# Router products of the two unmixed branch outputs beside the gate, and a mix per sample on three engines

**Profile.** One profiled execution on the slowest core, in us unless ns is written; L12 is line 12 of the kernel. 1 busy time (PEld: TensorE's weight loads), 2 busy tenths in 40 slices (PEclk: granted clock), 3 DMA queues, 4 the chain that ended last, 5 costly groups with the idle time before them and its releaser, 6 DMA issues. The chain is left out here.

```text
span 1610.2 us, 30596 instructions
## 1 busy us (share of the span) xinstructions
PE 1463.3 (91%) x10597; PEld 1306.3 (81%) x10597; DVE 915.8 (57%) x1788; ACT 673.1 (42%) x1393; POOL 637.0 (40%) x483
## 2 busy tenths in 40 slices
PE   5899999999699999999649999899996899899987
PEld 4799989998698989999638888788884688777776
DVE  5544445442788887444576776567764322367635
ACT  4355555563666665333223343334332211233354
POOL 3444455444777773100224444445543200122223
PEclk9899999998899999999569999999996999999978
DMA  6233444337344442000354444453336000021001
GB/s 223 72 116 111 136 145 144 106 125 281 131 159 168 170 171 81 2 1 2 133 213 121 126 126 126 125 129 58 55 44 181 5 1 1 18 72 30 2 8 47
DMA packets 99955, 159.54 MB, mean 99 GB/s; under 512 B 20745, under 2 KB 70482, under 8 KB 98782
## 3 DMA queue, kind: packets, MB, share of 16 engines
q1 hardware_dynamic: 86174, 138.67, 24.9%
q0 software_dynamic: 13632, 18.91, 7.1%
HBM read 116.42 MB, written 41.13 MB: 98 GB/s over the span
## 5 line engine op out<-in xcount | busy, mean ns | idle before, releaser
L1328 POOL DMA_INDIRECT m_sums<-x_y,m_ids x71 | 115.4, 1626 | 181.9 <-DMA m_sums<-x_y,m_ids 101.6
L931 DVE TENSOR_TENSOR hl<-hf,hh 128x256 fp32r<-128x256 f32 x152 | 127.0, 835 | 0.2
L742 PE MATMUL bank<-ring,x_hi 128*128 x284 | 119.1, 419 | 6.8 <-DVE x_lo L1516 6.8
L965 DVE TENSOR_TENSOR hf<-bank,ge 128x256 f32<-128x256 f32 x152 | 64.0, 421 | 104.5 <-ACT ge L907 102.9
L907 ACT ACTIVATE ge<-bank 128x256 f32<-128x256 f32 x152 | 58.2, 383 | 152.0 <-PE bank L744 151.9
L397 POOL TENSOR_TENSOR e_lo<-e_raw,e_hi 128x512 fp32r<-128x512 f32 x48 | 60.5, 1286 | 145.4 <-ACT e_hi L617 145.4
L743 PE MATMUL bank<-ring,x_hi 128*128 x284 | 112.5, 396 | 0.0
L744 PE MATMUL bank<-ring,x_lo 128*128 x284 | 112.4, 396 | 0.0
L375 POOL TENSOR_TENSOR qk<-rc,rs 128x512 f32<-128x512 f32 x64 | 81.1, 1278 | 68.2 <-DVE rs L682 67.0
L742 PE MATMUL bank<-xgh,w0h 128*128 128x256 f32 x304 | 87.9, 289 | 19.6 <-DVE xgl L978 12.2
L1465 ACT ACTIVATE x_hi<-bank 128x256 fp32r<-128x256 f32 x71 | 27.2, 384 | 187.5 <-PE bank L1409 179.2
(11 more groups left out here) (390 smaller groups left out, 4514.6 us busy)
## 6 DMA issues: line engine op xcount, KB each, us to landing
ring<-m_split SPq DMA_DIRECT2D x8, 3072.0 KB, 11.0
m_split<-e_hi SPq DMA_DIRECT2D x48, 256.0 KB, 3.4
m_split<-e_lo SPq DMA_DIRECT2D x48, 256.0 KB, 3.7
w0s<-in_c_Wi SPq DMA_DIRECT2D x11, 1024.0 KB, 7.4
w1s<-in_c_Wi SPq DMA_DIRECT2D x11, 1024.0 KB, 6.8
w2s<-in_c_Wo SPq DMA_DIRECT2D x11, 1024.0 KB, 5.6
wsub<-in_c_wT SPq DMA_DIRECT2D x32, 256.0 KB, 3.1
e_raw<-in_m_guT SPq DMA_DIRECT2D x32, 256.0 KB, 4.3
```

The lines of the kernel that those rows point to most:

```text
L742: pe.matmul(out, w[0], x[0], start=start, stop=False)
L931: dve.tensor_tensor(hl[m % LAG][:, :], hf[m % 2][:, :], hh[m % LAG][:, :].bitcast(F32), ALU.subtract).then_inc(b_hl, 1)
L965: dve.tensor_tensor(hf[f % 2][:, :], banks[2 + f % 2][:, 0:SW], ge[f % 2][:, :], ALU.mult).then_inc(b_hf, 1)
L1328: pool.indirect_dma_start(scr[3], bass.IndirectOffsetOnAxis(ap=ids[:, b:b + 1], axis=0), y[b % YB][:, :], None, bounds_check=N + P - 1, co ...
```

**Starting point.**

| what | value |
| --- | --- |
| median time | 1616.66 us |
| the profiled execution's own time | 1612.02 us |
| its span | 1610.2 us |
| first and last operation of `mix` in the trace | 767.67 and 803.82 us |
| first VectorE operation of the routing | 804.43 us |
| TensorE busy, whole span | 91% |
| mean granted TensorE clock, whole span | 0.946 |
| one GpSimd product of 128x512, beside VectorE's add of 128x512 | 1.42 and 1.42 us |
| ScalarE copy of two tiles of rows, 128x512 | 0.60 us |
| last mixed chunk done | 795.45 us |

**Computes.**

```python
# expert_out, share_out: [32, 64, 256]
gate_in = concatenate([expert_out[:, 0], share_out[:, 0]], axis=-1)
weights = softmax(relu(gate_in @ g0) @ g1, axis=-1)         # [32, 2]
h = expert_out * weights[:, 0] + share_out * weights[:, 1]  # per sample
logits = h @ router_weight.T + router_bias                  # [2048, 8]
topk_logits, topk_idx = top_k(logits, 4)
# the rows of h then go to their experts; (up + 1.0) * gate * ... inside them
```

**Modification.** The router products no longer read the mix. TensorE multiplies both branch outputs by the router weights, `eo` into one bank and `sT` into another: two tiles between the two gate products, the other fourteen behind the second one, and all of them ahead of the first transpose. VectorE later scales the two sets of logits by `z` and adds them and the bias in four small operations.

The mix is made in place: ScalarE scales `eo` for samples 0 to 15 one by one, GpSimd for samples 16 to 31 in four products of 128x512, and VectorE makes one fused multiply-add per sample into `sT`. Each scaling waits until the router products of its tokens have been made. The bias add (`+ 1`) goes behind the gate's rectifier on VectorE, the bias transpose behind the first group of row transposes, and its copy behind the first row copy.

```diff
 TensorE
-                pe.wait_ge(g_bias_plus, 1)
-                pe.transpose(banks[6][0:EM * 2 * JT, 0:P], gub[:, :], ident[:, :]).then_inc(g_bias_ready, 1)
+                def logits(bank, x, t):
+                    at = slice(t * P, (t + 1) * P)
+                    for k in range(KT):
+                        mm = pe.matmul(bank[:, t * EM:(t + 1) * EM], x[:, k, at], rw[:, k, :], start=k == 0, stop=k == KT - 1)
+                    return mm
+
+                def logits_of(t):
+                    logits(banks[4], eo, t)
+                    logits(banks[7], sT, t).then_inc(g_l, 1)
...
                 mm.then_inc(g_pe, 1)
+                for t in range(2):
+                    logits_of(t)
                 pe.wait_ge(g_step, 2)
...
                 mm.then_inc(g_pe, 1)
+                for t in range(2, PAIRS):
+                    logits_of(t)
                 for u in range(U):
-                    pe.wait_ge(g_h, KT * (u // 2) + KT)
+                    pe.wait_ge(g_h, 4 * (u + 1))
                     wait(pe, g_row, u - 1)
...
                     mm.then_inc(g_rows, 1)
-                    for t in range(2):
-                        at = slice((2 * u + t) * P, (2 * u + t + 1) * P)
-                        for k in range(KT):
-                            mm = pe.matmul(banks[4][:, (2 * u + t) * EM:(2 * u + t + 1) * EM], sT[:, k, at], rw[:, k, :],
-                                           start=k == 0, stop=k == KT - 1)
-                mm.then_inc(g_l, 1)
+                    if u == 0:
+                        pe.wait_ge(g_bias_plus, 1)
+                        pe.transpose(banks[6][0:EM * 2 * JT, 0:P], gub[:, :], ident[:, :]).then_inc(g_bias_ready, 1)
 GpSimd
                 pool.wait_ge(g_step, 8)
-                for m in range(M):
-                    wait(pool, g_h, m - 1)
-                    w = bcast(z[:, 0, (m // KT) * BS:(m // KT + 1) * BS], 2, S)
-                    pool.tensor_tensor(by(ew[m % 2][:, :]), by(part(eo, m)), w, ALU.mult).then_inc(g_ew, 1)
+                for q in range(ON_ACT // BS, NTB):
+                    pool.wait_ge(g_l, (q + 1) * (TB // P))
+                    for k in range(KT):
+                        at = by(eo[:, k, q * TB:(q + 1) * TB])
+                        pool.tensor_tensor(at, at, bcast(z[:, 0, q * BS:(q + 1) * BS], 2, S), ALU.mult).then_inc(g_sw, 1)
 ScalarE
+                act.wait_ge(g_step, 8)
+                for b in range(ON_ACT):
+                    act.wait_ge(g_l, b // 2 + 1)
+                    act.activation(of(eo, b), of(eo, b), ACT.Copy, scale=z[:, 0, b:b + 1]).then_inc(g_ew, 1)
                 for u in range(U):
+                    if u == 1:
+                        act.wait_ge(g_bias_ready, 1)
+                        act.activation(bt[:, :], banks[6][0:EM * 2 * JT, 0:P], ACT.Copy).then_inc(g_bias, 1)
                     act.wait_ge(g_rows, u + 1)
 VectorE
-                for m in range(M):
-                    s = part(sT, m)
-                    w = bcast(z[:, 1, (m // KT) * BS:(m // KT + 1) * BS], 2, S)
-                    dve.tensor_tensor(by(s), by(s), w, ALU.mult).then_inc(g_sw, 1)
-                    dve.wait_ge(g_sw, m + 1)
-                    dve.wait_ge(g_ew, m + 1)
-                    dve.tensor_tensor(s, ew[m % 2][:, :], s, ALU.add).then_inc(g_h, 1)
+                for r in range(2):
+                    last = dve.tensor_copy(zt[r * S:(r + 1) * S, :, :], z[r * S:(r + 1) * S, :, r:B:2])
+                last.then_inc(g_step, 1)
+                for b in range(B):
+                    if b < ON_ACT:
+                        dve.wait_ge(g_ew, b + 1)
+                    else:
+                        dve.wait_ge(g_sw, KT * ((b - ON_ACT) // BS + 1))
+                    dve.scalar_tensor_tensor(of(sT, b), of(sT, b), z[:, 1, b:b + 1], of(eo, b), ALU.mult, ALU.add).then_inc(g_h, 1)
+                dve.wait_ge(g_step, 9)
                 dve.wait_ge(g_rb, 16)
-                dve.wait_ge(g_l, 1)
-                dve.tensor_tensor(lg[:, :, :], banks[4][:, 0:PAIRS * EM].rearrange("p (t e) -> p t e", e=EM),
-                                  bcast(rb[:, :], 1, PAIRS), ALU.add).then_inc(g_done, 1)
+                dve.wait_ge(g_l, PAIRS)
+                of_e, of_s = (k[:, 0:PAIRS * EM].rearrange("p (t e) -> p t e", e=EM) for k in (banks[4], banks[7]))
+                dve.tensor_tensor(lg[:, :, :], of_e, bcast(zt[:, 0, :], 2, EM), ALU.mult)
+                dve.tensor_tensor(ls[:, :, :], of_s, bcast(zt[:, 1, :], 2, EM), ALU.mult).then_inc(g_step, 1)
+                dve.wait_ge(g_step, 10)
+                dve.tensor_tensor(lg[:, :, :], lg[:, :, :], ls[:, :, :], ALU.add).then_inc(g_step, 1)
+                dve.wait_ge(g_step, 11)
+                dve.tensor_tensor(lg[:, :, :], lg[:, :, :], bcast(rb[:, :], 1, PAIRS), ALU.add).then_inc(g_done, 1)
```

More of the change, by code:

```diff
@@ L1006, in mix @@
         rb = sb("rb", [P, EM])
-        ew = [sb(f"ew{k}", [P, TB]) for k in range(2)]
+        zt = sb("z_of_tokens", [P, 2, PAIRS])
+        ls = sb("lg_shared", [P, PAIRS, EM])
         wrap = sb("m_wrap", [P, EM])
@@ L1012, in mix @@
         g_step, g_pe, g_ew, g_sw, g_h, g_rows, g_row, g_l, g_rb, g_done = (sem(n) for n in (
-            "g_gate_step", "g_gate_products", "g_expert_weighed", "g_shared_weighed", "g_mixed",
+            "g_gate_step", "g_gate_products", "g_expert_weighed", "g_expert_weighed_late", "g_mixed",
             "g_rows_ready", "g_rows_copied", "g_logits_ready", "g_router_bias_in", "g_logits_done"))
@@ L1018, in mix, with of @@
         BS = TB // S
-        M = NTB * KT
         U = PAIRS // 2
+        ON_ACT = B // 2
         def by(ap):
             return ap.rearrange("p (b n) -> p b n", n=S)
-        def part(t, m):
-            return t[:, m % KT, (m // KT) * TB:(m // KT + 1) * TB]
+        def of(t, b):
+            return t[:, :, b * S:(b + 1) * S]
         with nc.Block() as block:
@@ L1080, in _ @@
                 pool.wait_ge(g_step, 8)
-                for m in range(M):
-                    wait(pool, g_h, m - 1)
-                    w = bcast(z[:, 0, (m // KT) * BS:(m // KT + 1) * BS], 2, S)
-                    pool.tensor_tensor(by(ew[m % 2][:, :]), by(part(eo, m)), w, ALU.mult).then_inc(g_ew, 1)
+                for q in range(ON_ACT // BS, NTB):
[3 more added lines that the diff above has]
+                        pool.tensor_tensor(at, at, bcast(z[:, 0, q * BS:(q + 1) * BS], 2, S), ALU.mult).then_inc(g_sw, 1)
             @block.scalar
             def _(act):
-                act.wait_ge(g_bias_ready, 1)
-                act.activation(bt[:, :], banks[6][0:EM * 2 * JT, 0:P], ACT.Copy).then_inc(g_bias, 1)
                 act.wait_ge(g_const, 1)
@@ L1104, in _ @@
                 dve.tensor_copy(gi[:, KT:2 * KT, :], sT[:, :, 0:N:S]).then_inc(g_step, 1)
-                dve.wait_ge(g_gub, 16 * (1 + NTB))
-                ub = gub[:, :].rearrange("p (e q) -> p e q", e=EM)[:, :, JT:]
-                dve.tensor_scalar(ub, ub, 1.0, None, ALU.add).then_inc(g_bias_plus, 1)
                 dve.wait_ge(g_num, 1)
@@ L1119, in _ @@
                                   ALU.max).then_inc(g_step, 1)
+                dve.wait_ge(g_gub, 16 * (1 + NTB))
+                ub = gub[:, :].rearrange("p (e q) -> p e q", e=EM)[:, :, JT:]
+                dve.tensor_scalar(ub, ub, 1.0, None, ALU.add).then_inc(g_bias_plus, 1)
                 dve.wait_ge(g_const, 2)
```

**Forecast.** TensorE at 1.2 GHz was taken to bound the block: products until 801.5, queued transposes until near 809, block end about 809 against 804.1, roughly 4 to 5 us lost. Forecast 1620.5 us, range 1603 to 1625 us.

**After the run.** The edit hardly moved the run time (+0.29%).

The changed kernel took 1619.72 us (median of 20 runs, 1613.94 to 1624.86), beside 1614.36 us for the kernel before in as many runs of the same measurement. The ratio is 1.0029, with a 95% interval of 1.0018 to 1.0040: 2.9 to 6.5 us slower. The medians alone lie 5.4 us apart. The predicted time was 1620.5 us, 3.8 us above the 1616.66 us known before. The profiled execution took 1621.01 us, its span is 1619.2 us.

The account below looks back on a forecast made before the run.

Parts of the forecast that it names:

- TensorE bounds the block, not the mix: From first transpose to logits TensorE works without a gap at 1.2 GHz; 64 products instead of 32, started before the mix.
- ScalarE's half: ScalarE's half of the mix in the changed block, claimed to hide behind the router products.
- Fourteen tiles: Router products behind the second gate product: four products per tile, 1.83 us, together 25.6 us, ending at 801.5.
- The eight groups of transposes: Behind all router products: eight groups near 0.9 us and the bias transpose end near 809, last row copy near 810.
- The prediction's own two ends: At the block's end: last row copy near 810, yet the block ends about 809, against 804.1.
- GpSimd's last two products of 128x512: GpSimd's last pair in the mix, 2.8 us, starting at 801.5 when the router products end.
- VectorE's last eight samples: End of the mix, behind GpSimd's last pair: samples end near 806, logits near 808.
- Two tiles between the gate products: Router products from the first gate product's end near 770.3 until 774.0; the second gate product then ends at 775.9.
- Work of 8 columns will not hold the clock up: Clock condition for the router products: 8-column products alone should leave it at 0.50, 1.2 GHz.
- The other side: Unbroken work from 768 keeps 2.4 GHz: tiles 0.92 us, block closes near 792, 1604.5 us; faster by over 0.2%: chance 0.27.

**Why the prediction was right.**

The forecast was a small loss, 1620.5 us; measured were 1619.72 us and a ratio to the kernel before of 1.0029 (1.0018 to 1.0040). That the two times lie only 0.8 us apart is in part luck: as a difference, 3.8 us were forecast and 4.7 us measured, and the kernel before was 2.3 us faster in this measurement than in the one the forecast started from. The cause is the one it named: **the change doubles the router products from 32 to 64, and each costs TensorE 0.43 us at the lower clock of 1.2 GHz, the pace of its weight loads, whether it has 8 or 128 columns.** The kernel before plus nothing but these early, doubled products took 1625.16 us beside 1616.02 us (ratio 1.0046, 1.0033 to 1.0060); the rest of the change alone, the mix per sample and the late biases, took 1612.41 us (ratio 0.9974, 0.9964 to 0.9984). In the block itself, measured from its first operation to the first of the routing, these are +7.9 and -4.6 us, and the whole change is +3.7: 40.5 against 36.8 us.

Point by point:

- *TensorE bounds the block, not the mix.* It held as the main term. TensorE was busy for 29 of the 29 us from 771 to 800 us of the changed kernel. The 32 added products are 13.6 us of its work, of which 7.2 us fill the time that it waited for the mix in the kernel before. But the mix was not without worth: TensorE before waited idle until 783.91 us for the first mixed chunk, and making the mix sample by sample ends that wait earlier. With the mix of the change and the router products as they were before, TensorE's first transpose came 11.5 us into the block instead of 16.2. The prediction took ScalarE's half to be hidden, which held, and did not weigh this gain by itself.
- *Fourteen tiles (128 tokens, four products each) of 1.83 us behind the gate, 25.6 us.* Measured 1.70 us, 799.94 - 776.19 = 23.8 us. The 1.83 us was the length of a row that joins eight overlapping weight loads; the distance from one start to the next is shorter. It made the sum 1.8 us too long.
- *The eight groups of transposes queue behind all products at near 0.9 us each, the last row copy ends near 810 us and the block about 809, against 804.1.* The last row copy ended at 808.14 us and the routing began at 809.02 us, in a block that started 0.9 us later. (The prediction's own two ends do not fit: the block cannot end ahead of its last copy.) From the first transpose to the end of the last, 7.4 us were measured against about 7.6 us forecast, but that this fits is luck. Only the first groups took 0.9 us. Then the clock came back to 1.00, a group took 0.63 us, and the last ones waited for the row copies, which followed each other at 0.80 us because their buffers had to be stored first. The prediction had neither the rise of the clock nor the row stores. With each group of transposes set between the products and the number of products kept, the kernel took 1622.29 us (ratio 1.0035, 1.0019 to 1.0051), and its block 43.4 us. Every group put ahead of a product delays the product on which the last scaling and the last eight samples wait. Thus the work on TensorE remains as the cause, and spreading the transposes this way does not undo it; whether another order would gain something was not tried.
- *GpSimd's last two products of 128x512, 2.8 us, then VectorE's last eight samples, ending near 806, and the logits near 808.* The pair took 2.04 us: the 1.42 us of the kernel before were measured beside a VectorE operation, and the pair now ran alone. VectorE's eight samples ended at 804.65 us and the logits at 805.70 us, so this chain did not end the block.
- *Two tiles between the gate products.* The prediction put them in the sum without comment. They took 3.4 us of TensorE inside the gate. The mixing weights were ready 9.8 us into the block, against 11.0 us before, and 7.1 us in the changed kernel with the products put back behind the transposes: the two tiles took back 2.7 of the 3.9 us that moving the bias transpose had gained there.
- *Work of 8 columns will not hold the clock up.* This was the condition on which the sign hung, and it held: 29 us without a gap at 0.50. The other side, a clock held up by unbroken work alone, was priced at 1604.5 us, with tiles of 0.92 us and a block closing 12 us earlier; its condition did not come about. With the same number of products and loads, but the 8 columns repeated to 128, the clock was back at 1.00 from about 775 us, a tile took 0.90 us, the block 27.6 us, and the kernel 1605.86 us (ratio 0.9937, 0.9918 to 0.9956). So the low clock is what makes the added products a loss: at 2.4 GHz the same 64 products leave the changed kernel 10 us ahead of the kernel before with its clock low. What wider products would bring to the kernel before was not tried. An estimate from its rows: its last chunk was mixed at 795.45 us, and two groups of transposes and products follow, 2.45 us each at the lower clock and half that at the higher, so its block would end some 5 to 6 us earlier at best, and about half of the 10 us may belong to the clock alone.

The Trainium skill, "TensorE: Matmul & The Clock Gate", Part 1, ties the higher clock to sustained activity of TensorE and says that it does not count instructions. Read as "a busy engine is a fast one", that would have given the case priced at 1604.5 us; this trace shows otherwise, with TensorE busy for 29 of 29 us and the clock at 0.50 throughout. The same products at 128 columns had it back, as had the unbroken transposes of 128 columns at the end of the block, so here a busy engine alone was not enough.

What stays open: the profiled span grew by 9.0 us, of which the trace shows 3.7 in the block and 0.9 ahead of it. The rest arises in stages that were not changed and is no larger than what single runs of one kernel differ by; the interval of 2.9 to 6.5 us holds the block's 3.7 us.

**What to carry to other kernels.**

Splitting a linear product over two unmixed operands, so that it can start earlier, doubles it; ask first which engine has room, and price one small product by its weight load, from start to start of neighbours. Where TensorE works through narrow products at the lower clock, count them at that clock, and try whether wider ones, whose columns hide behind the loads (up to 128 did here), bring it back. And when a change combines a gain (-4.6 us here) with a cost (+7.9 us), time its parts apart before giving up the whole.

**What was not expected of the hardware.**

- Products with sixteen times the columns made the kernel faster. Against the changed kernel as it is, 128 columns instead of 8 took the block from 40.5 to 27.6 us, because two products and their loads take 0.85 us at 1.2 GHz at either width, and 0.45 us once the clock is back at 2.4 GHz.
- Transposes alone brought the clock back, too: in the changed kernel it rose at about 804.8 us, behind float32 transposes of 128 columns, whose rows show no gap from 799.94 us on, while the 29 us of narrow products ahead of them had left it at 0.50.
- VectorE's multiply-add of 128x128 from memory took 0.87 us each while GpSimd made products of 128x512, and 0.27 us each afterwards. The Trainium skill, "SBUF — State Buffer", section "Who interferes with whom", says that a VectorE instruction with two inputs in this memory contends with a GpSimd instruction that reads it; this trace agrees, with 0.87 against 0.27 us.
